# Expert input rows scattered to slot order during attention, with plain loads in the expert stage

### What is the reference?

```python
# x: (4, 2048, 256) float32, 16 heads of 16 columns, causal attention, 8 experts with top-2 routing
xn = _layernorm(x, axis=-1)
out = x + attention(xn, w_qkv, w_o) + moe(xn, gate_w, gate_up_proj, down_proj)

def moe(x, gate_w, gate_up_proj, down_proj):        # all B*T = 8192 tokens
    hidden = x.reshape(-1, H)
    routing_weights = softmax(hidden @ gate_w.T)
    topk_weights, topk_indices = top_k(routing_weights, 2)
    topk_weights = topk_weights / (sum(topk_weights) + EPS)
    routed = zeros((N, E)).at[rows, topk_indices].set(topk_weights)
    routed = routed / (sum(routed) + EPS)
    gate, up = split(einsum('th,ehq->teq', hidden, gate_up_proj))
    return sum(einsum('teq,eqh->teh', silu(gate) * up, down_proj) * routed[:, :, None], axis=1)
```

### Which lines change?

The slot array now holds whole rows: 257 words for each slot, 256 of the normalised row and one with the number of the output row. Since padding slots must be defined, ScalarE's queue clears the array by 36 DMAs of 0.5 MB in every second step of the first two attention groups. From the third group on SyncE loads 128 normalised rows at a time, twice side by side, GpSimd puts the output row numbers beside them, and two indirect DMAs write them to their slots: four or five such tiles in a group, at steps that have no diagonal mask. The copy of the next group's values on GpSimd moves from step 33 to step 6. In the expert stage GpSimd only scatters outputs; SyncE loads each tile with one plain DMA, eight tiles ahead, and the loads of the first four tiles are issued at the end of attention, behind its last stores.

```diff
-BUILD_STEP = 33
+BUILD_STEP = 6
+CLEAR_GROUPS = 2
+ROW_TILES = [[] for _ in range(GROUPS)]
+for _t in range(TOK // P):
+    ROW_TILES[CLEAR_GROUPS + _t * (GROUPS - CLEAR_GROUPS) * P // TOK].append(_t)
+SEND_STEPS = [(12, 14), (16, 18), (24, 26), (28, 30), (32, 34)]
+ROWS_STEP, FIFTH_STEP = 8, 20
...
+class SlotRows:
+    COUNT = 4
+    CLEAR = 4
+    def __init__(self, nc, ctx):
+        self.of = [ctx.enter_context(nc.sbuf_tensor(f"rows{q}", [P, HALVES, ROW], F32)) for q in range(self.COUNT)]
...
+def slot_tile(slot_d, n):
+    return slot_d.rearrange("(n p h) w -> n p h w", p=P, h=HALVES)[bass.ds(n, 1)].squeeze(0)
... attention, SyncE
+            def load_rows(tile):
+                q, at = tile % rows.COUNT, tile * P
+                if tile >= rows.COUNT:
+                    sp.wait_ge(rows_sent[q], 16 * HALVES * (tile // rows.COUNT))
+                sp.dma_start(rows.of[q][:, :, 0:D], xn_d[at:at + P, :].unsqueeze(1).to_broadcast([P, HALVES, D])
+                             ).then_inc(rows.loaded[q], 16)
...
+                    if s == ROWS_STEP:
+                        for tile in ROW_TILES[g][:rows.COUNT]:
+                            load_rows(tile)
+                    if s == FIFTH_STEP:
+                        for tile in ROW_TILES[g][rows.COUNT:]:
+                            load_rows(tile)
...
             for kind, n in after_last():
                 if kind == "evac":
                     store(GROUPS - 1, n)
+            for q in range(rows.COUNT):
+                sp.wait_ge(rows_sent[q], 16 * HALVES * GROUPS)
+            for q in range(rows.COUNT):
+                sp.dma_start(rows.of[q][:, :, :], slot_tile(slot_d, q)).then_inc(rows.loaded[q], 16)
... attention, GpSimd
-            def place(g, q, where):
-                tile, rank = g * (SENDS // 2) + q // 2, q % 2
-                if where != "first":
-                    wait_alone(pool, slot_sent[q], 16 * g, passed)
-                nc.gpsimd.tensor_copy(slot_now[q][:, :], slots[:, bass.ds(tile, 1), rank])
-                nc.gpsimd.tensor_copy(token_now[q][:, :], tokens[:, bass.ds(tile, 1), rank, :].squeeze(1)).then_inc(slot_picked, 1)
-                wait_alone(pool, slot_picked, SENDS * g + q + 1, passed)
-                nc.gpsimd.indirect_dma_start(slot_d, bass.IndirectOffsetOnAxis(slot_now[q][:, 0:1].bitcast(U32), 0),
-                                             token_now[q][:, :], None,
-                                             bounds_check=SLOT_TILES * TS - 1).then_inc(slot_sent[q], 16)
+            def place(tile, rank):
+                q = tile % rows.COUNT
+                if tile == 0 and rank == 0:
+                    wait_alone(pool, rows.cleared, 16 * CLEARINGS, passed)
+                if rank == 0:
+                    wait_alone(pool, rows.loaded[q], 16 * (tile // rows.COUNT + 1), passed)
+                    nc.gpsimd.tensor_copy(rows.of[q][:, :, D:ROW].bitcast(I32), tokens[:, tile, :].unsqueeze(2)).then_inc(row_named, 1)
+                    wait_alone(pool, row_named, tile + 1, passed)
+                nc.gpsimd.indirect_dma_start(slot_d, bass.IndirectOffsetOnAxis(slots[:, tile, rank:rank + 1].bitcast(U32), 0),
+                                             rows.of[q][:, rank, :], None,
+                                             bounds_check=SLOTS - 1).then_inc(rows_sent[q], 16)
...
-                    if s % 4 == 2 and s // 4 < SENDS:
-                        place(g, s // 4, where)
+                    for tile, steps in zip(ROW_TILES[g], SEND_STEPS):
+                        if s in steps:
+                            place(tile, steps.index(s))
... attention, ScalarE
+            def clear_rows(n):
+                act.dma_start(slot_d.rearrange("(n p r) w -> n p r w", p=P, r=rows.CLEAR)[n], clear[:, :, :]).then_inc(rows.cleared, 16)
...
+                    if g < CLEAR_GROUPS and s % 2 == 0 and g * NSTEP // 2 + s // 2 < CLEARINGS:
+                        clear_rows(g * NSTEP // 2 + s // 2)
... route
-            sp.wait_ge(made, 7)
-            sp.dma_start(slot_d.rearrange("(p n) c -> p (n c)", p=P),
-                         pad[:, :, :].rearrange("p n c -> p (n c)")).then_inc(pad_sent, 16)
-            sp.wait_ge(pad_sent, 16)
... experts, SyncE
-            sp.dma_start(idx[:, :, :].rearrange("p n c -> p (n c)"),
-                         slot_d.rearrange("(p n) c -> p (n c)", p=P)).then_inc(idx_loaded, 16)
+            for r in range(rows.COUNT, XG):
+                load_rows(r, r)
...
+                if not last_ones(n, XG):
+                    sp.wait_ge(xT_done, n + 1)
+                    sp.wait_ge(scattered[r % YR], 16 * HALVES * (XG // YR * k + r // YR + 1))
+                    load_rows(n + XG, r)
... experts, GpSimd: gather is gone
-            pool.wait_ge(idx_loaded, 16)
-            for n in range(AHEAD):
-                gather(n)
-            for n in range(SLOT_TILES + BEHIND):
-                if n + AHEAD < SLOT_TILES:
-                    gather(n + AHEAD)
-                if n >= BEHIND:
-                    scatter(n - BEHIND)
+            for n in range(SLOT_TILES):
+                scatter(n)
```

More of the change, by code:

```diff
@@ L41 @@
 SLOT_TILES += -SLOT_TILES % 8
-SLOT_COLS = SLOT_TILES * TS // P
+SLOTS = SLOT_TILES * TS
+HALVES = TS // P
+ROW = D + 1
 XN_UNIT = 2.0 ** 10
@@ L135 @@
 SPLIT_STEPS = [[13, 16], [25, 29]]
-BUILD_STEP = 33
+BUILD_STEP = 6
[5 more added lines that the diff above has]
+ROWS_STEP, FIFTH_STEP = 8, 20
+assert max(len(of) for of in ROW_TILES) <= len(SEND_STEPS)
 SPREAD = [[], [1], [1, 3], [1, 3, 4], [0, 1, 3, 4], [0, 1, 2, 3, 4], [0, 1, 1, 2, 3, 4]]
@@ L188, in group @@
         return of[:, t:t + BATCH_TILES, cols].rearrange("p t (h d) -> p t h d", d=HD)
+class SlotRows:
[3 more added lines that the diff above has]
+        self.of = [ctx.enter_context(nc.sbuf_tensor(f"rows{q}", [P, HALVES, ROW], F32)) for q in range(self.COUNT)]
+        self.loaded = [ctx.enter_context(nc.semaphore(f"rows_loaded{q}")) for q in range(self.COUNT)]
+        self.cleared = ctx.enter_context(nc.semaphore("rows_cleared"))
+def slot_tile(slot_d, n):
+    return slot_d.rearrange("(n p h) w -> n p h w", p=P, h=HALVES)[bass.ds(n, 1)].squeeze(0)
 class FfnWeights:
@@ L617, in load_qk_of, with attention @@
                               ).then_inc(loaded, 16)
-def attention(nc, ops, split_d, v_all, o_d, sums_d, slots, tokens, slot_d, ends, tile_expert, w_o, w_o_sb, gate_up, down, stage, ffn):
+def attention(nc, ops, split_d, v_all, o_d, sums_d, slots, tokens, slot_d, clear, rows, xn_d, ends, tile_expert, w_o, w_o_sb, gate_up, down, stage, ffn):
     with ExitStack() as ctx:
@@ L646, in attention @@
         SENDS = 2 * TOK // P // GROUPS
-        slot_now = [sb(f"slot_now{q}", [P, 1], I32) for q in range(SENDS)]
-        token_now = [sb(f"token_now{q}", [P, 2], I32) for q in range(SENDS)]
         pS = [ps(f"pS{u}", [P, CH]) for u in range(PS_RING)]
@@ L671, in attention @@
         w_lo_done = sem("w_lo_done")
-        slot_picked = sem("slot_picked")
-        slot_sent = [sem(f"slot_sent{q}") for q in range(SENDS)]
+        row_named = sem("row_named")
+        rows_sent = [sem(f"rows_sent{q}") for q in range(rows.COUNT)]
+        CLEARINGS = SLOTS // (P * rows.CLEAR)
         SPLIT = 3
@@ L875, in _ @@
             every_period(period)
-            for q in range(SENDS):
-                pool.wait_ge(slot_sent[q], 16 * GROUPS)
             pool.wait_ge(w_lo_done, 2 * EXPERTS * KC)
@@ L1095, in _, with route @@
                     values(GROUPS - 1, 1, GROUPS // 2 - 1, s, x)
-def route(nc, logits, weights, slots, tokens, ends, slot_d, ops, split_d, ident, w_largest, ffn):
+def route(nc, logits, weights, slots, tokens, ends, clear, ops, split_d, ident, w_largest, ffn):
     NT = TOK // P
@@ L1136, in route @@
         slot_i = sb("slot_i", [P, 2, NT], I32)
-        slot_p = sb("slot_p", [P, 2, NT], I32)
-        slot_c = sb("slot_c", [P, 2, NT], I32)
-        pad = sb("pad", [P, SLOT_COLS, 2], I32)
         largest = sb("ffn_largest", [P, 2])
@@ L1158, in route @@
         counted = sem("counted")
-        pad_sent = sem("pad_sent")
         w_step = sem("w_step")
-        slot_split = sem("slot_split")
         largestT_done = sem("largestT_done")
@@ L1175, in _ @@
             nc.gpsimd.memset(zero[:, :], 0.0).then_inc(made, 1)
-            nc.gpsimd.iota(tokens[:, :, :, 0], [[P, NT], [0, 2]], base=0, channel_multiplier=1).then_inc(made, 1)
-            nc.gpsimd.iota(tokens[:, :, :, 1], [[P, NT], [TOK, 2]], base=0, channel_multiplier=1).then_inc(made, 1)
-            nc.gpsimd.iota(pad[:, :, :], [[0, SLOT_COLS], [2 * TOK, 2]], base=0, channel_multiplier=0).then_inc(made, 1)
+            nc.gpsimd.iota(tokens[:, :, :], [[P, NT], [TOK, 2]], base=0, channel_multiplier=1).then_inc(made, 1)
+            nc.gpsimd.memset(clear[:, :, 0:D], 0.0)
+            nc.gpsimd.iota(clear[:, :, D:ROW].bitcast(I32), [[0, SlotRows.CLEAR], [0, ROW - D]], base=2 * TOK, channel_multiplier=0)
             pool.wait_ge(made, 3)
```

(48 more changed lines are left out.)

### What did one profiled run look like?

The page is one execution under the profiler, slowest core; times in us unless marked ns, Lnnn a source line. Parts: engine busy times, 40 slices in busy tenths (PEclk is TensorE's granted clock), DMA queues, the critical chain, the costliest instruction groups (busy, mean ns, idle before and its releaser), DMA issues. The chain is left out here.

```text
span 2172.4 us, 56004 instructions
## 1 busy us (share of the span) xinstructions
PE 1904.3 (88%) x20908; PEld 882.2 (41%) x20909; DVE 1652.3 (76%) x2078; ACT 1555.8 (72%) x3228; POOL 848.2 (39%) x1299
## 2 busy tenths in 40 slices
PE   5885599999999999999999999999999799999940
PEld 3553133333333333333333333323332588888840
DVE  6666989999889988898988989999893234444347
ACT  4664088888888888888888888888888455555520
POOL 4222032222423323334233243432423577777740
PEclk9998599999999999999999999999999899999975
DMA  5775202021120221202202033020200444555549
GB/s 165 238 237 142 35 7 39 7 39 21 32 44 8 46 30 24 50 8 46 44 9 46 5 53 53 8 46 11 40 17 7 147 146 158 178 153 173 155 153 351
DMA packets 126026, 172.31 MB, mean 79 GB/s; under 512 B 23653, under 2 KB 93806, under 8 KB 125808
## 3 DMA queue, kind: packets, MB, share of 16 engines
q1 hardware_dynamic: 99440, 125.13, 23.7%
q0 software_dynamic: 17920, 35.82, 5.6%
q10 hardware_dynamic: 8448, 8.39, 1.1%
HBM read 108.68 MB, written 62.14 MB: 79 GB/s over the span
## 5 line engine op out<-in xcount | busy, mean ns | idle before, releaser
L974 ACT ACTIVATE prob<-pS 128x512 f32<-128x512 f32 (+3 forms) x2560 | 1204.3, 534 | 204.5 <-PE pS L1031 169.7
L907 DVE TENSOR_REDUCE part_max<-pM 128x2 f32<-128x1024 f32 (+1 forms) x1024 | 1161.1, 1187 | 110.0 <-PE pM L1003 95.5
L1052 PE MATMUL pO<-prob,v_op 128*32 128x256 f32 (+1 forms) x9216 | 711.2, 380 | 26.8 <-ACT oT_sb L953 26.6
L1031 PE MATMUL pS<-q_op,k_op 50*128 50x512 f16 (+3 forms) x2560 | 523.5, 355 | 38.3 <-ACT prob L974 38.1
L1003 PE MATMUL pM<-k_op,q_op 48*128 48x512 f16 (+3 forms) x2560 | 482.7, 354 | 41.4 <-DVE part_max L907 27.8
L859 POOL TENSOR_SCALAR_AFFINE_SELECT prob<-prob 128x512 f32<-128x512 f32 x256 | 163.7, 639 | 576.1 <-ACT prob L974 575.1
L1031 PEld LDWEIGHTS pS<-q_op,k_op 50*128 50x128 f16 x2560 | 147.9, 93 | 539.5 <-ACT prob L974 486.9
L1052 PEld LDWEIGHTS pO<-prob,v_op 128*32 128x32 f32 x9216 | 183.4, 108 | 337.8 <-issue 169.9
L1531 PE MATMUL pGU<-xgT,v_low 128*128 128x256 f16 x1728 | 203.1, 275 | 2.5 <-ACT xgT L1442 2.4
L1531 PEld LDWEIGHTS pGU<-xgT,v_low 128*128 x1728 | 169.4, 99 | 32.6 <-issue 4.4
L825 POOL DMA_INDIRECT slot_d<-token_now,slot_now x128 | 131.8, 1030 | 114.3 <-POOL token_now L823 52.1
(11 more groups left out here) (167 smaller groups left out, 1415.0 us busy)
## 6 DMA issues: line engine op xcount, KB each, us to landing
split_d<-parts SPq DMA_DIRECT2D x64, 256.0 KB, 2.5
ys<-y_d SPq DMA_DIRECT2D x32, 512.0 KB, 10.8
q_op<-split_d SPq DMA_DIRECT2D x96, 128.0 KB
k_op<-split_d SPq DMA_DIRECT2D x96, 128.0 KB
x_sb<-in_L_attn_x SPq DMA_DIRECT2D x16, 512.0 KB, 5.3
stage<-in_L_ffn_gate_up_proj SPq DMA_DIRECT2D x32, 256.0 KB, 3.3
xn_d<-xn_parts SPq DMA_DIRECT2D x16, 512.0 KB, 6.0
o_d<-oT_sb SPq DMA_DIRECT2D x256, 32.0 KB
```

The source lines that it names most:

```text
L907: nc.vector.tensor_reduce(part_max[c % 2][:, :, pairs[0], qt % QT, slot], pM[bank][:, :, 0:w], AX.X, ALU.max).then_inc(bank_read[bank], 1)
L974: nc.scalar.activation(prob[s % RING][:, h, w0:CH], pS[score_bank(GH * s + h)][:, w0:CH], ACT.Exp, scale=kappa).then_inc(exp_done, 1)
L1031: nc.tensor.matmul(pS[score_bank(GH * s + h)][:, w0:CH], k_op[u][rows, i, kt * P:(kt + 1) * P], q_op[u][rows, i, c * CH + w0:(c + 1) * CH] ...
L1052: last = nc.tensor.matmul(pO[h * VW:(h + 1) * VW, w0:w1], v_op[u][:, kt, h, :], prob[s % RING][:, h, w0:w1], start=kt == 0 and x == 0, sto ...
```

### What were the times without the change?

| what | value |
|---|---|
| time, median of 3 runs | 2174.37 us (2173.58 to 2177.78) |
| profiled execution | 2174.32 us, span 2172.4 us |
| attention stretch 300 to 1600 us: TensorE, ScalarE, VectorE, GpSimd busy | 1227.0, 1128.4, 1172.3, 429.9 of 1300 us |
| the same stretch: granted TensorE clock | 1.00 |
| 280 to 400 us: ScalarE busy | 105.2 of 120 us |
| expert stretch 1760 to 2060 us: TensorE, GpSimd busy | 293.8, 233.1 of 300 us |
| the same stretch: DMA engines busy, rate | 55%, 166 GB/s |
| plain 256 KB load, issue to landing (expert weights in the staging buffer, median) | 3.3 us |
| small scatter of token numbers, issue to landing (median) | 2.2 us |

### What did the forecast say?

TensorE was taken to bound both touched stages nearly everywhere. Terms of -5.6 - 4 - 0.8 - 0.5 + 5.4 summed to -5.5 us, giving 2168.9 us, with a range of 2160 to 2180 us.

### What happened to the run time?

The kernel needs nearly the same time, 0.45% less.

| | before | after |
|---|---|---|
| time, median of 8 runs each | 2174.33 us (2172.40 to 2177.78) | 2164.10 us (2162.59 to 2167.82) |
| span of the profiled execution | 2172.4 us | 2161.6 us |
| GpSimd busy, whole span | 848.2 us | 659.7 us |
| expert stretch 1760 to 2060 us before, 1721 to 2078 us after: longest wait of TensorE for an output buffer | 2.5 us | none listed |

The ratio of the times is 0.9955, with a 95% interval from 0.9944 to 0.9965: about 10 us faster.

What follows compares the result with a forecast made beforehand.

Steps and rivals of the forecast that it cites:

- TensorE bounds both stages, and the gathers are worth only the waits they cause: Attention and expert stages: TensorE busy 94% and 98% of their middles, so removed gathers gain only the TensorE waits they cause.
- The steady part: Expert stage: ScalarE's 41.1 us of waits for output scatters reach TensorE as 6.2 us; 4 us of gain counted.
- The entry: Start of expert stage: first tile's load follows the last attention store directly, landing near 1699.3 us; about 5.6 us go.
- The clears: Attention: 36 DMAs of 0.5 MB at 0.454 us each cost ScalarE's queue 16.3 us; a third charged, 5.4 us.
- the routing: Routing: loses about 0.5 us of VectorE work, counted as gain.
- The tail: End of expert stage: the last scatters leave about 0.8 us earlier.
- the sends: GpSimd in attention: issue time kept, copies lost, diagonal steps avoided; about zero, since TensorE hardly waits for the mask.

### Why the forecast of 5.5 us was half of what came

The change moves the gathering of the experts' rows from indirect DMAs in the expert stage to scatters in attention. It made the kernel 10.2 us faster by the medians, 2174.33 to 2164.10 us. Two effects make it. GpSimd, which issued four indirect DMAs for each tile back to back (5.45 us a tile) and could not keep TensorE's pace (5.24 us), issues two now: 7.4 us. And the first expert tile no longer waits for an index load and a gather behind it: 5.95 us, of which 3.2 come back at once. The time of 2164.10 us lies inside the range from 2160 to 2180 us, and the direction was right; three sizes were not.

**TensorE bounds both stages, and the gathers are worth only the waits they cause.** This held: from tile 9 to tile 37 both kernels take the same 5.24 us a tile, and what was lost later was lost in waits of TensorE. What the prediction did not see is where those waits came from. GpSimd is busy 233 of 300 us in the kernel before, which looks as if a fifth of its time were free. In fact it was occupied without a break: from the index load to its last scatter no wait was over 0.7 us, and the unused share was 0.3 us between any two issues. Its 220 issues in 300 us are 5.45 us for the four of a tile; TensorE needs 5.24. It lost ground in the early tiles, which TensorE does in 4.44 us as they have no projection of attention outputs to do, and then a little with each tile: its lag, from an output's copy to the issue of its scatter, grew from 2.65 us at tile 0 to 17.4 us at tile 48. An output buffer is wanted again four tiles later, after 21 us. The lag of 17.4 us, 1.3 us to the issue of the second scatter and the 2.5 us in which a scatter lands by the median already add up to that, so nothing was left to take up one that landed late, and TensorE stood; the longest wait was for a scatter that had been issued at 1976.38 us and released ScalarE at 1983.43, beside the block loads.

**The steady part: 4 us forecast, 7.38 measured.** This term of the gain was sized worst. It took two thirds of the 6.2 us that TensorE waited for output buffers, as if part would stay. What the late tiles lost is the sum of their stretched steps, and all of it went. That it was GpSimd's issues and not the traffic is shown by two runs: with the gathers replaced by plain loads of as many bytes on SyncE (of fixed rows, so the selection is left out), tile 9 to tile 71 took 325.14 us, the same as after the change; and with 256 KB more traffic a tile added to the changed kernel, the time stayed at 2163.81 us, although the scatters then landed up to 7.5 us after their issue. With eight output buffers instead of four in the kernel before, the time was 2174.35 us, no gain that can be measured: the waits for buffers are gone, but GpSimd still has 288 issues to make and leaves scatters for the end. One run does not fit as simply. With two more indirect DMAs a tile on GpSimd that move no rows, the changed kernel took 2173.38 us, but such issues are shorter (5.1 us for four), the lag stayed under 8.3 us, and the time went in one stall by way of SyncE's loads and in 4.0 us at the end that are unexplained.

The Trainium skill, "DMA: Bandwidth & Descriptors", section "SWDGE vs HWDGE vs iDMA", says that the descriptors of a GpSimd DMA are computed in software by its cores, and those of SyncE and ScalarE in hardware. The traces show no descriptors, but their durations fit that: a mean of 1.07 us recorded for a gather of 128 rows on GpSimd, a median of 0.33 us for 256 rows by one plain load on SyncE.

**The entry: 5.6 us forecast, 5.95 measured,** with idle TensorE down from 11.82 to 5.86 us and a first tile at 1698.66 us, against 1699.3 forecast. What the prediction missed is the return of 3.2 us. Eight row loads of 257 KB now stand ahead of the softmax sums in SyncE's order. The 6.55 us reciprocal of these sums on VectorE starts at 1705.87 us instead of 1701.46, just when the first tile wants its hidden product, and TensorE waits 3.63 us. With the sums issued ahead of four of the loads the kernel took 2161.06 us, 3.0 less, and its trace shows 2.4 of the 3.2 us regained.

**The clears: 5.4 us charged, 1.50 measured.** That is what the stretch from the first to the eighth attention output grew by, in which ScalarE's queue clears the array with 36 DMAs of 0.5 MB. This term was mis-sized by a factor of more than three. An issue costs ScalarE 0.338 us and not the 0.454 of an output store, 12.2 us in all, of which at most 1.5 show in the time of the stretch. How much of the 1.5 us is the clears stays open: a run with the clears alone met a fall of the granted clock to 0.82 and 0.85 in the middle of the stretch, and in executions whose first attention output comes late, at 284 us, the stretch is as long without the clears (171.88 us) as with them (171.99 us). Over the spans the misses add up: 3.4 us of the steady part, 3.9 of the clears and 1.2 of small ones on one side, 3.2 of the return at the entry on the other, together the 5.3 us between the forecast 5.5 and the 10.8 of the two profiles.

**The rest.** The first attention output came 0.76 us earlier (0.5 forecast for the routing), though the traces of kernels that are alike up to there also differ by 2 to 3 us. The tail is 0.4 us shorter (0.8 forecast). The later 14 groups of attention took 1.02 us less, where about zero was forecast for the sends; but four traces with attention's later groups as before spread from 1240.43 to 1241.42 us, and the changed kernel's 1240.30 us lies only 0.13 us below them. That gain is not shown.

### What carries over to other kernels?

Before an engine is called idle, look at what ends its waits: if, as here, nearly all of them are gaps between its own issues and its longest wait is 0.7 us, it is full, and its rate per tile has to be set against the other engines' rate. A lag table over the stage (work ready against work issued) shows this where a mean over a window does not, and it shows, as with eight buffers here, that a longer ring does not cure it: TensorE waits less in the middle, and left-over issues stand at the end. When loads are pulled forward, list what now stands behind them in the same queue, and put the small one with a long computation behind it first.

### What did the runs show of the hardware?

- An indirect DMA of 128 rows costs GpSimd a mean of 1.05 us (scatter) or 1.07 us (gather) recorded and 0.30 us of gap where it does both back to back, one in 1.36 us; one whose indices all lie out of bounds still has a median of 0.97 us, though it moves no rows. As the Trainium skill says in "Perfetto Trace Analysis", section "DMA Instruction — SWDGE (GPSIMD)", the recorded end is that of the descriptors' generation and not of the data's: in the kernel before, output scatters are recorded for a median of 1.03 us and landed a median of 2.5 us after the start of their issue.
- The issues of the same scatter have a median of 0.97 us where GpSimd has room, and of 1.03 us (up to 1.48) where it alternates with gathers. Why was not tested.
- With 256 KB more plain loads a tile (219 GB/s in place of 169) the output scatters landed a median of 3.8 us after their issue, and 7.5 at most, in place of 2.5 and 4.2.
- After a gap of TensorE of only 5.86 us the granted clock was 0.50 all the same, as after one of 11.82 us, with the first transposes at 1698.66 and 1704.89 us; it read 1.00 again from 1706 us on in the changed kernel and from 1713 us on in the one before. In the changed kernel with two indirect DMAs a tile added that move no rows, a gap of 3.3 us, up to 1796.35 us, stands beside a clock of 0.53 from 1795 to 1800 us.
- Part of the spread between executions lies ahead of attention's first output: with the granted clock at 0.77 to 0.82 from 270 to 285 us it came at 281 to 282 us, and with 0.50 there at 284 us.
